# Neighbour sums of 28 of 49 node tiles by count matrices built on chip, the other 21 by a gather per edge

**Profiler page.** One profiled execution on the slowest core, in us unless ns is written; L12 is line 12 of the kernel. 1 busy time (PEld: TensorE's weight loads), 2 busy tenths in 40 slices (PEclk: granted clock), 3 DMA queues, 4 the chain that ended last, 5 costly groups with the idle time before them and its releaser, 6 DMA issues.

```text
span 3433.8 us, 41147 instructions
## 1 busy us (share of the span) xinstructions
PE 1933.2 (56%) x12524; PEld 1483.0 (43%) x12524; DVE 1137.4 (33%) x3241; ACT 567.8 (17%) x1466; POOL 1877.1 (55%) x1886
## 2 busy tenths in 40 slices
PE   0897435363534536363543536353436999999952
PEld 0785223141422414141322314142235989999931
DVE  7225635231221313131131313122142444444433
ACT  4221012110000001010000101000012444444421
POOL 0666676777777776777777777777730000000046
PEclk9997656565655656565555656565567999999975
DMA  6445767733333333333333333333363111111146
GB/s 203 132 124 173 239 197 265 243 97 100 111 102 115 99 114 98 114 98 102 116 98 114 102 114 97 101 108 103 115 201 141 45 45 45 45 44 45 45 128 184
DMA packets 222972, 408.63 MB, mean 119 GB/s; under 512 B 58662, under 2 KB 150782, under 8 KB 221734
## 3 DMA queue, kind: packets, MB, share of 16 engines
q0 software_dynamic: 90144, 244.10, 24.6%
q1 hardware_dynamic: 132614, 161.82, 14.2%
HBM read 328.74 MB, written 77.00 MB: 118 GB/s over the span
## 4 chain that ended last, share of the span: by engine, by line
POOL 36%; PE 33%; issue 14%; DVE 6%; DMA 5%; ACT 1%; DVEq 1%; POOLq 1%; PEld 1%; PEldq 1%; SPq 0%; ACTq 0%
POOL rows L596 30%; PE bank L1018 4%; PE bank L1020 4%; PE bank L1019 4%; DMA rows<-xn_split,srcw 3%; POOL neigh L648 3%; PE bank L928 3%; POOL routed L637 3%; PE bank L1033 2%; PE bank L1035 2%; PE bank L1034 2%; PE bank L898 2%; PE bank L916 2%; PE bank L938 2%; DVEq L1064 1%
## 5 line engine op out<-in xcount | busy, mean ns | idle before, releaser
L596 POOL DMA_INDIRECT rows<-xn_split,srcw x1666 | 1676.8, 1006 | 693.7 <-issue 497.4
L816 PE MATMUL bank<-rows,hot 128*128 128x256 f16 x1666 | 612.9, 378 | 1134.0 <-DMA rows<-xn_split,srcw 1091.5
L816 PEld LDWEIGHTS bank<-rows,hot 128*128 128x128 f16 x1666 | 216.7, 130 | 1339.9 <-DMA rows<-xn_split,srcw 1085.8
L1321 DVE TENSOR_TENSOR hot<-lane,dstf 128x512 f16<-128x512 f16 (+1 forms) x441 | 282.8, 659 | 1046.7 <-PE bank L818 1043.4
L818 PE MATMUL bank<-rows,hot 128*128 128x257 f16 x1666 | 624.6, 385 | 0.0
L648 POOL DMA_INDIRECT neigh<-expert_out,ypos x98 | 96.5, 985 | 767.5 <-DMA expert_out<-xnt 737.9
L1018 PE MATMUL bank<-rows,arena 128*128 128x256 f16 x1344 | 367.6, 274 | 1.0 <-DVE rows L1572 1.0
L1019 PE MATMUL bank<-rows,arena 128*128 128x256 f16 x1344 | 367.5, 273 | 0.0
L1020 PE MATMUL bank<-rows,arena 128*128 128x256 f16 x1344 | 367.5, 273 | 0.0
L1561 DVE SCALAR_TENSOR_TENSOR xt<-bank,cst,xt 128x256 f32<-128x256 f32 x336 | 162.5, 484 | 380.3 <-ACT xt L769 380.3
L818 PEld LDWEIGHTS bank<-rows,hot 128*128 128x128 f16 x1666 | 217.4, 131 | 70.3
(11 more groups left out here) (255 smaller groups left out, 2351.1 us busy)
## 6 DMA issues: line engine op xcount, KB each, us to landing
rows<-xn_split,srcw POOLq DMA_INDIRECT x1666
w_split<-arena SPq DMA_DIRECT2D x24, 768.0 KB, 4.2
arena<-w_split SPq DMA_DIRECT2D x8, 2304.0 KB, 16.2
arena<-in_wT SPq DMA_DIRECT2D x24, 688.0 KB, 6.5
arena<-in_wT SPq DMA_DIRECT2D x24, 640.0 KB
rows<-routed SPq DMA_DIRECT2D x56, 256.0 KB, 2.7
expert_out<-xnt SPq DMA_DIRECT2D x56, 256.0 KB, 2.2
xt<-in_x SPq DMA_DIRECT2D x49, 128.0 KB, 3.7
```

The lines of the kernel that those rows point to most:

```text
L596: pool.indirect_dma_start(rows[:, g * WG + m, 0:2 * C], None, XH, bass.IndirectOffsetOnAxis(ap=srcw[:, t % 2, e:e + 1], axis=0))\
L816: pe.matmul(AG[:, 0:C], hot[:, g, m, :], r[:, 0:C], start=(i == 0 and m == 0), stop=False, skip_group_check=True)
L1321: dve.tensor_tensor(hot[:, i % RG, 0:n, :], lane[:, None, :].broadcast_to((P, n, P)), dstf[:, t % 2, WG * i:WG * i + n, None].broadcast_to ...
```

**Starting point.**

- median of 3 runs: 3443.05 us (3435.76 to 3444.84)
- the profiled execution, its own time: 3435.44 us
- its span, first to last instruction: 3433.8 us
- instructions: 41147
- mean granted TensorE clock: 0.699 of full speed
- moved by DMA: 408.63 MB, 119 GB/s over the span

**Reference program.**

```python
x = jax.random.normal(..., (6250, 256)); src, dst = randint(0, 6250) x 200000; sorted by dst
xn = _layernorm(x)
neigh_sum  = segment_sum(xn[src], dst, num_segments=6250)
neigh_mean = neigh_sum / maximum(degree, 1)
gnn = relu(concatenate([xn, neigh_mean]) @ W + b);  gnn = gnn / norm(gnn)
x = x + gnn + mix(xn)                    # mix: q, k, v, key sums over all nodes, W_out
x = x + ffn(_layernorm(x))               # router, top 2 of 8 experts, silu(x w1) * (x w3) @ w2
```

**Modification.** Tiles 0 to 27 (`TC = 28`) no longer gather a row per edge. For each of them the kernel builds, on chip, a matrix that counts for every source node and every node of the tile the edges between them, and multiplies it with the normalised rows, which are still in SBUF (`xhl`). The 128 nodes of a tile are 64 pairs; a pair's edges lie within one window of 128 consecutive edges that begins at a multiple of 16 (a tile with a pair for which that does not hold goes through the old one-column path). For a pair DVE makes two one-hot matrices, edges by source lane (128 wide) and edges by source tile and node of the pair (98 wide), PE multiplies them into a 128 x 98 block of counts (`build`), ACT copies it from PSUM into the count matrix as float16 (`spread`), five pairs at a time, 13 steps a tile; then 98 matmuls of 256 columns (`total`) sum over the 49 source tiles, high and low half. Tiles 28 to 48 keep the gather per edge; both kinds run at once, interleaved by due times in `plan()`.

To prepare, the kernel writes the edges in one line to DRAM (`edges`), copies them to overlapping windows of 128 at every 16th edge (`edge_windows`, 6.4 MB), finds each pair's first edge (14 Sign passes on ACT with accumulators, 14 indirect DMAs, comparisons) and fetches the windows by 14 more indirect DMAs; the keys are turned by PE and stand twice, as adjacent float16 elements.

The batches of four are ordered anew by due times over both kinds of tiles, tile 48 alone at the end. The weight splitting goes in 48 half pieces with smaller buffers. The weights of experts 0 to 6 are loaded in the middle of the last counted batch's update ("experts"), when the places of `xhl` and the counts are free, that of expert 7 after the last batch.

```diff
+TC = 28
+PAIRS = P // 2
+PG = 5
+STEPS = -(-PAIRS // PG)
+GATHER_FIRST, GATHER_TILE = 900, 540
+COUNT_FIRST, COUNT_TILE = 3103, 325
...
+    for t in range(TC):
+        for i in range(STEPS):
+            at = count_time(t) + step * i
+            items.append((at - 2 * step, "pairs", (t, i)))
+            items.append((at - 0.02, "count", (t, i)))
+            items.append((at + 0.5 * step, "spread", (t, i)))
...
+            def pairs_hot(t, i):
+                k, n, g = STEPS * t + i, step_pairs(i), t // 2
+                u = PAIRS * (t % 2) + PG * i
...
+                if k >= CR:
+                    dve.wait_ge(s_cb, k - CR + 1)
+                for to, cols, key in ((hotb, P, 0), (hota, AKEYS, 1)):
+                    shape = (P, n, cols // 2, 2)
+                    last = dve.tensor_tensor(to[:, k % CR, 0:n, :].rearrange("p m (c d) -> p m c d", d=2),
+                                             lane[:, 0:cols].rearrange("p (c d) -> p c d", d=2)[:, None, :, :].broadcast_to(shape),
+                                             keyt[:, g, key, u:u + n, :][:, :, None, :].broadcast_to(shape), ALU.is_equal)
+                last.then_inc(s_chot, 1)
...
+            def build(t, i):
+                k = STEPS * t + i
+                pe.wait_ge(s_chot, k + 1)
+                if k > 1:
+                    pe.wait_ge(s_cev, k - 1)
+                for m in range(step_pairs(i)):
+                    last = pe.matmul(CB[k % 2][:, m * AKEYS:(m + 1) * AKEYS], hotb[:, k % CR, m, :], hota[:, k % CR, m, :],
+                                     start=True, stop=True, skip_group_check=True)
+                last.then_inc(s_cb, 1)
+
+            def total(t, i):
+                if i == 0:
+                    pe.wait_ge(s_cev, STEPS * (t + 1))
+                    if t:
+                        pe.wait_ge(s_neic, t)
+                for a in range(AS * i, min(AS * i + AS, TILES)):
+                    pe.matmul(CAG[:, 0:C], counts[t % 2][:, a, :], xhl[:, a, 0:C], start=(a == 0), stop=False,
+                              skip_group_check=True)
+                    last = pe.matmul(CAG[:, 0:C + 1], counts[t % 2][:, a, :], xhl[:, a, C:2 * C + 1], start=False,
+                                     stop=(a == TILES - 1), skip_group_check=True)
...
+            def spread(t, i):
+                k = STEPS * t + i
+                n = 2 * step_pairs(i)
...
+                act.wait_ge(s_cb, k + 1)
...
+                act.activation(counts[t % 2][:, :, 2 * PG * i:2 * PG * i + n],
+                               CB[k % 2][:, 0:n * TILES].rearrange("p (d a) -> p a d", a=TILES), ACT.Copy).then_inc(s_cev, 1)
...
+                if g > 5:
+                    for k in range(2 * (g - 6), 2 * (g - 5)):
+                        act.wait_ge(s_dm, 32)
+                        act.drain()
+                        act.activation(signs, lastb, ACT.Sign, bias=firsts[:, 1, k:k + 1], accum_out=firsts[:, 2, k:k + 1])
...
+                if name == "windows":
+                    pool.wait_ge(s_lrow, 2)
+                    pool.wait_ge(s_ew, 16)
+                    for g in range(KG):
+                        pool.indirect_dma_start(near.bitcast(I32)[:, g * P:(g + 1) * P], None, EW,
+                                                bass.IndirectOffsetOnAxis(ap=lrow[:, 1, g:g + 1], axis=0)).then_inc(s_near, 16)
...
+                if name == "experts":
+                    sp.wait_ge(s_cag, TC)
+                    sp.wait_ge(s_neic, TC)
+                    sp.wait_ge(s_nt, BATCH_OF[TC - 1] + 1)
...
+                    for e in range(EXP - 1):
+                        load_expert(e)
```

More of the change, by code:

```diff
@@ L90, in plan @@
     items = []
[L91 to L104, removed]
+    group = GATHER_TILE / 10 / GROUPS
+    for t in range(TC, TILES):
+        for i in range(GROUPS):
+            at = gather_time(t) + group * i
+            items.append((at - 2.9 * group, "gather", (t, i)))
+            items.append((at - 1.4 * group, "hot", (t, i)))
+            items.append((at - 0.01, "sum", (t, i)))
+        items.append((gather_time(t) - 6.5 * group, "window", (t,)))
+        items.append((gather_time(t), "extra", (t,)))
+        items.append((gather_time(t + 1) - group + 0.6, "neighbours", (t,)))
+    step = COUNT_TILE / 10 / STEPS
+    for t in range(TC):
[4 more added lines that the diff above has]
+            items.append((at + 0.5 * step, "spread", (t, i)))
+        items.append((count_time(t + 1), "extra", (t,)))
+        items.append((count_time(t + 2) - step + 0.5 if t < TC - 1 else count_time(TC) + 12, "totals", (t,)))
+    items += [(count_time(TC) - 0.02 + 0.8 * i, "count", (TC, i)) for i in range(STEPS)]
+    for i in range(4):
+        items.append((70 + 2 * i, "linear", (i,)))
+    items.append((93, "slide", ()))
+    items += [(125, "starts", ()), (165, "windows", ()), (200, "valid", ()), (206, "decode", (0,)), (212, "decode", (1,))]
+    items += [(222 + 2 * i, "columns", (i,)) for i in range(-(-KG // 4))]
+    for k in range(NODE_GROUPS + 2):
+        items.append((75 + 13.0 * k, "keys", (k,)))
+    mixed = 75 + 13.0 * (NODE_GROUPS + 2)
     items.append((mixed, "mix", ()))
@@ L108, in plan @@
     items.append((mixed + 110, "scales", ()))
[L109 to L110 removed]
+    for c in range(HALVES):
+        items.append((mixed + 130 + 5.0 * c, "split", (c,)))
     free = mixed + 10
[L112 to L114 removed]
+    for b, tiles in enumerate(BATCH):
+        t = tiles[-1]
+        begin = max(free, ready_time(t))
+        gap = 5.0 if b < BATCHES - 1 else 3.0
         for n, stage in enumerate("ABCDEFGHIJ"):
@@ L157, in tail @@
         def tail(first, cols):
-            return arena[:, TLO + first:TLO + first + cols]
+            assert TLO + first + cols <= ULO
+            return part(TLO + first, cols)
         def tail4(first):
[L161 to L174, removed]
+            return part(first, BT * C).rearrange("p (t c) -> p t c", c=C)
+        xtb = [tail4(ULO + 1024 * i) for i in range(2)]
@@ L1036, in second @@
                 last.then_inc(s_f2, 1)
[L1038 to L1039 removed]
+            pe.wait_ge(s_we, 16 * EXP)
             expert = {0: weights_at(0)}
```

623 lines of the change are left out of this document (472 added, 151 removed).

**Estimate beforehand.** The number of POOL's indirect DMAs was taken as the bound. 108 + 890 + 106 + 35 + 43 + 116 + 5 + 130 = 1433, + 123 tail + 828 gave span 2384, forecast 2391 us; own range 2290 to 2480, wider 2215 to 2570.

**After the run.** Faster: a run takes 26.9% less time than it did.

The changed kernel took 2515.41 us (median; 2510.61 to 2520.28) against 3443.91 of the kernel before on the same chip: ratio 0.7308, interval 0.7287 to 0.7329. The forecast was 2391, 124 us less. The result lies inside 2215 to 2570, but above the 2290 to 2480 that the forecast itself was given. The profiled execution took 2519.2 us, span 2517.6.

The account below looks back on a forecast made before the run.

Parts of the forecast that it names:

- its own sign: Stated failure test: the prediction fails if POOL's idle time for PE is well outside 40 to 260 us.
- Set-up: Before the first gather: Sign passes on ACT move it from 88 to about 108 us, bounds 88 and 125.
- What the compares do to POOL: DVE compares stretching POOL's gathers: 116 us for pair compares (bounds 0 and 190), 43 for one-hots, 5 in key preparation.
- the hot row: Earlier profile's one-hot compares on DVE: 1.04 ns an element plus 157 ns fixed, giving the upper bound of 535 us.
- Waits: POOL waiting for PE to free the ring during the gathers: 130 us, bounds 40 to 260.
- I double the share: POOL's old waits for PE, 134 us over 2424 or 5.5%, doubled to 11% of 1190 us: 130 us.
- Everything else on POOL: Issue within 890 us for 714 gathers, 106 us for 80 scatters, 35 us for 28 window gathers.
- Tail: From last gather to first expert matmul: 123 us in place of 94, bounds 95 and 150.
- POOL undisturbed: Rival: short compares don't hold POOL and PE keeps up; last gather 1222, total 2180 us; chance 0.16.
- DVE at 1.04 ns an element: Rival: DVE becomes the bound, pair compares costing 535 us; last gather near 1510, total 2470 us; chance 0.16.
- PE at half clock: Rival: gaps keep PE's clock low and its 1500 us fill the gather stage; total 2590 us; chance 0.11.
- Fallback: Rival: tiles whose pairs exceed their window gather one at a time, 330 us a tile, making it slower; chance 0.02.

Follow-up runs that it names:

- The earlier start: Changed kernel with the eight zero stores moved behind the windows and the Sign passes behind the last normalised rows: 2481.79 us, ratio 0.7215.
- the fastest version: Earlier-start kernel with six places for pair compares, ordered four steps ahead, and one Newton step in place of three: 2359.49 us, ratio 0.6861.
- the ring of compares is deep: Earlier-start kernel with six places in place of three for pair compares, ordered four steps ahead in place of two: 2414.92 us, ratio 0.7014.

**Why the prediction held, and where it didn't.**

The total was right to 5%, in part by luck: two terms were mis-sized with opposite signs (101 us too much for compares, 220 too little for waits), and one was not in the sum. By its own sign, POOL's idle time for PE well outside 40 to 260 us, the prediction of the waits fails.

- *Set-up: first gather at 108.* It came at 122. The Sign passes cost 16 us, against 20 in the sum; SP's eight zero stores, about 18 us, were not counted, though the sum counted other stores that SP passes. The earlier start shows both gone.
- *What the compares do to POOL: 116 + 43 + 5 us.* Measured: 738.4 - 714 x 0.946 = 63 us for everything. The charge was too high by 101; the lower bound (0 for the pair compares) was near in size, but they do hold POOL. Into 75 gathers nothing of DVE but pair compares fell: 0.979 us on average, where 191 gathers beside an idle DVE took 0.949; where compares stand one behind the other, one gather took 2.31. Why they cost so much less than in proportion is not shown. They took the durations forecast, 489 and 405 ns for 0.49 and 0.41: 84 ns for 150 elements, 0.56 each, far from the hot row's 1.04. The Trainium skill (VectorE: DVE Perf Modes, "The perf-mode tier table") gives 16-bit tensor_tensor two results a cycle; the trace agrees, at 0.56 ns an element. The rule of the Trainium skill (GPSIMD Engine Reference, "Key points") that POOL contends with DVE instructions of two SBUF inputs agrees with the gather of 2.31 us, and so with packed 16-bit compares too. The 116 us that the prediction took to be due by it did not come.
- *Waits: 130 us, bounds 40 to 260.* This is the step that failed: 350. "I double the share" took the share from a stage in which POOL set the pace. After the change the updates' chain over DVE and PE sets it, and POOL's idle time is the rest. The mechanism was named (DVE in fixed order with work queued behind), its size was not: a share of POOL's time is the wrong base. The terms were also not independent, since a shorter gather hardly shortens a stage in which POOL waits: of the 475 us of gathers that were left out, 76 came off the time. That most of the 101 us not spent on stretching came back as waiting in the same way is an inference.
- *Everything else on POOL*: 207.9 of issue (214 in the 890), 108 for 80 scatters (106), 35 for windows (35). Together 1433 + 14 - 101 + 220 - 6 + 2 = 1562, the last gather. Tail 128 (123), the rest 827 (828).
- *Rivals.* POOL undisturbed: nearly right on the gathers, wrong on the time, as PE and DVE held it. DVE at 1.04 ns an element: no, though its 2470 is the nearest to what was measured; DVE's time in steps B and E is on the path. PE at half clock: no, the granted clock was 0.87 from 130 to 1560 us. Fallback: no, 714 gathers ran.
- What stays open: a ring of four groups of rows was not tried, so how much of POOL's and PE's waiting for each other (94.6 us of it for rows) a deeper ring would take is not known; nor what makes up the 217 us that POOL still waits in the fastest version, nor what order and volume each give once the ring of compares is deep.

**What to carry to other kernels.**

When work moves off the engine that sets the pace, the waits of that engine after the change are not the old share of them: add up the longest chain from engine to engine (here ten steps of an update, with f32 matmuls and small drained DVE instructions) and compare it with the new volume. Test volume by leaving half of it out: an engine that loses half its work without moving the time is following, if the edit changes nothing else (here the drain and the clock did change). Compare the kernels stage by stage, too: an order that ends one stage earlier can put the same work behind it. When an item is moved later, look for who reuses its buffer as well as who reads its result.

**What the runs showed of the hardware.**

A 16-bit compare of 640 elements with two SBUF operands took 489 ns (of 490 elements 405). A single 0.69 us one-hot compare stretched an indirect DMA from 0.95 to 1.25 us; four pair compares without a gap stretched one to 2.31, and twelve with two one-hot compares to 6.49. With each pair of them made twice and a drain in between no indirect DMA took over 2 us, and the mean of 714 was 1004 ns. Leaving out half of the count matmuls lowered the granted clock from 0.87 to 0.81, between the two levels: 1309 matmuls at 0.11 us are 144 us, and PE's busy time fell by 97. Eight zero stores over 86 partitions held SP's queue for 20.13 us, 2.5 each.
